# State-space stage of a decoder: sample order, table load, fp8 preparation and zero products rearranged

## The chip, the cores and the metric

The kernel runs on all 8 cores of one Trainium2 chip. Each core computes 2 of the 16 samples, and the cores exchange nothing. The time is the device time of the slowest core in microseconds.

## The reference

Two decoder layers over x of shape 16x128x256. The first layer has a state-space sublayer (that which is changed), a cross attention with 32 heads of 8, and an fp8 linear layer; the second a causal attention with 16 heads of 128, a WKV recurrence, and a gated ternary feed-forward. A residual and a layer norm stand behind each sublayer. The state-space sublayer is, cut to what matters:

```python
z, xBC, dt = split(u @ W_in)            # 512, 512 + 64 + 64, 4
xBC = silu(causal_dwconv(xBC, conv_w, conv_b))      # 4 taps
dt  = softplus(dt + dt_bias);  A = -exp(A_log)
L   = exp(segsum(dt * A))                # lower triangle, per head
y   = ((C @ B.T) * L * dt) @ x + D * x   # 4 heads of 128
y   = rmsnorm(y * silu(z)) * norm_w
out = layernorm(u + y @ W_out)
```

## The kernel before

Every engine has one instruction list, written by hand; waits on semaphores order the engines among each other. Each stage has a function per engine: `mamba_tensor`, `mamba_scalar`, `mamba_gpsimd`, `mamba_vector` for the state-space stage, then `cross_*`, then the rest. The samples are i = 0 and 1. All inputs are loaded by one queue (SP) in a fixed order.

The state-space stage, in the order of its data: PE forms the logits of dt for both samples (products of 4 columns into bank 7) and then the channel chunks, 128 channels by 256 positions each, both samples side by side (`channels(c)`, two products of 256 columns, L329). Chunk 4 holds B and C, the state chunk; chunks 0 to 3 hold x. ACT takes the logits through abs, relu, exp and ln under the table `natural_log_exp_and_others`, loads the table `exp_and_others` (L395), and copies each chunk with the last tap's weight (`channels_out`, L386). DVE adds the three other taps (L486), in the groups (4), (0, 1), (2, 3). ACT's tanh and a DVE operation make the silu: `bcT` from chunk 4 (L494), `u` from chunks 0 and 1 (L497) and 2 and 3 (L499, after the tanh in L420). POOL forms dt, dt * A and the input of the segment sums; PE sums these (L348), ACT takes the exp (`decay`). PE forms C B^T (L352), DVE masks it (L502) and forms four weighted 128x128 matrices per sample (`wm`, L507). PE transposes `u` (L361), ACT copies it (`xs_m`, L425) and scales it by D, a head at a time (`xd`, L428). PE multiplies `wm` and `xs_m` (L371). The gate z is a product of 512 columns per sample (`gate`, two halves, L333), ACT's tanh (`ez`, L402) and a DVE operation (`zg`, L511). DVE adds and multiplies (L514, L517) to `yg`, the gated output. ACT sums its squares (L434); PE transposes it (L309), ACT copies it (L436), PE projects it with `w_out` (L317), whose four parts ACT scaled by `norm_w` (L398). POOL forms the root mean square factor (L456, L458). DVE adds the residual (L524) and takes the statistics of the layer norm, POOL its power (L231, L234), DVE applies it (L239). Both samples go through most of these steps in one loop over i.

`prepare_fp8` is independent work for a later stage, in three calls on DVE: part 0 before the residuals (L1881 to L1886), part 1 (L1889) and the last part (L1892, L1894) each between a sample's statistics and its L239.

The cross attention begins with the transposes of x and its projections (`x_transposed`, `x_projected`, behind `context_keys` and `context_queries`, products on the context alone). DVE cuts keys and queries of the first half into bf16 parts (L904 to L913 for the keys, L922 to L930 for the queries), PE transposes them, and scores and maxima follow. `keep_busy(n, times)` issues products of 512 columns on a tile of zeros (`warm`, L221) whose result is unused; four of them stand in L804, behind the last transposes of queries and ahead of `maxima_transposed(0)`, which waits for DVE. The state-space stage has none.

Of the kernel before, what the change touches and what calls it, by code (L numbers as in the profile page):

```python
# [30 lines left out]
ACT = mybir.ActivationFunctionType  # L31
ALU = mybir.AluOpType
# [5 lines left out]
KD = D // 128  # L38
# [25 lines left out]
def decoder(nc, a):  # L64
    ctx = ExitStack()
    with ctx:
# [232 lines left out]
        GM_BANK = (7, 2)  # L299
# [3 lines left out]
        def chunk_psum(c):  # L303
            return bank[2 if c == 4 else 3 + c][:, 0:BT]

# [14 lines left out]
        def mamba_tensor(pe):  # L320
            pe.wait_ge(s_warm, 1)

# [9 lines left out]
            def gate(i, k):  # L332
                last = nc.tensor.matmul(bank[i][:, :], xT[:, k, i * T:(i + 1) * T], w_z[:, k, :], start=k == 0, stop=k == KD - 1)  # L333
                if k == KD - 1:
                    last.then_inc(m_z, 1)

            for i in range(B):
# [4 lines left out]
            channels(4).then_inc(m_bc, 1)  # L342
# [15 lines left out]
            pe.wait_ge(m_silu, 4)  # L358
            for i in range(B):
                for c in range(4):  # L360
                    last = nc.tensor.transpose(bank[3 + i][:, c * T:(c + 1) * T], u[:, c, i * T:(i + 1) * T], ident[:, :])  # L361
                last.then_inc(m_xs, 1)
            pe.wait_ge(m_dec, 2)
            gate(1, 0)
            for i in range(B):
                pe.wait_ge(m_xse, i + 1)
                pe.wait_ge(m_wm, 4 * i + 4)
                if i == 1:
                    gate(1, 1)
                for h in range(NH):  # L370
                    last = nc.tensor.matmul(bank[5 + i][:, h * 128:(h + 1) * 128], wm[:, i, h, :], xs_m[:, i, h * 128:(h + 1) * 128],  # L371
                                            start=True, stop=True)
                last.then_inc(m_y, 1)

        def mamba_scalar(act):
# [11 lines left out]

            act.wait_ge(m_lg, 1)
# [5 lines left out]
            nc.scalar.activation(dts[:, 3, :], dts[:, 2, :], ACT.Ln, bias=1.0).then_inc(m_sp, 1)  # L394
# [1722 lines left out]
```

## Time and profile before

| | us |
|---|---|
| median of 3 runs | 198.22 (197.85 to 199.16) |
| the profiled execution, measured | 197.86 |
| its slowest core, span | 196.1 (cores 193.6 to 196.1) |
| PE busy on that core | 169.7 (87%) |
| DVE busy | 129.6 (66%) |
| ACT busy | 101.1 (52%) |
| POOL busy | 51.1 (26%) |

The span runs from the first to the last instruction of a core. Busy time of PE is modelled and counts overlapping products once. The granted clock is the share of TensorE's pulses that a stretch got by the profiler's events; the pace at which equal products follow one another shows the clock too, 0.43 us for 256 columns of float32 at 1.2 GHz and 0.21 us at 2.4 GHz. Times in timelines are from the start of the span.

### The profile page before, as it was taken

The page shows a single profiled execution, that of the slowest core. Times are in us where ns is not written, and L with a number is a line of the kernel's source. Part 1 is how long each engine was busy: PE and PEld are TensorE (multiplying, and loading weights), DVE is VectorE, ACT ScalarE, POOL GpSimd, SP SyncE. Part 2 cuts the span into 40 slices and gives each one's busy share as a digit, 9 for nine tenths or more (in the row PEclk, how much of TensorE's full clock was granted, in tenths as well). Part 3 has the DMA queues.
Part 4 walks back from the last instruction along what each step waited for, and adds up shares of the span by engine and source line. Part 5 has one row for each costly group of instructions (what it writes and reads, how often), then busy time and mean ns, then how long its engine had stood idle before and what let it go on. Part 6 is the DMA issues. An engine that isn't in the chain of part 4 may idle for free.

```text
span 196.1 us, 3948 instructions; the slowest of 8 cores (193.6 to 196.1 us)
## 1 busy us (share of the span) xinstructions
PE 169.7 (87%) x1455; PEld 124.2 (63%) x1455; DVE 129.6 (66%) x374; ACT 101.1 (52%) x251; POOL 51.1 (26%) x112
## 2 busy tenths in 40 slices
PE   0998899886798987998979999999979998877980
PEld 0883686753456554677866979797949876443440
DVE  1069986978946688225182898868797247698873
ACT  3457861455856476246676577544343765060710
POOL 8340034589900011000010100001005055334711
PEclk9999999999969999999999999999999999999997
DMA  5999999960000003995011000000000000000000
GB/s 178 239 308 200 240 416 328 314 246 20 3 0 3 3 3 135 269 331 216 15 55 57 0 0 2 0 3 0 3 2 0 0 3 0 0 0 0 3 28 27
DMA packets 5667, 17.90 MB, mean 91 GB/s; under 512 B 784, under 2 KB 2960, under 8 KB 4880
## 3 DMA queue, kind: packets, MB, share of 16 engines
q1 hardware_dynamic: 5648, 17.64, 29.5%
q8 instruction: 12, 0.20, 0.4%
q14 instruction: 7, 0.06, 0.1%
HBM read 17.38 MB, written 0.26 MB: 90 GB/s over the span
## 4 chain that ended last, share of the span: by engine, by line
PE 58%; DVE 28%; ACT 6%; issue 4%; DMA 2%; POOL 2%; POOLq 0%; DVEq 0%
PE pair L1145 13%; PE pair L1158 8%; PE pair L1206 5%; PE pair L1169 3%; PE pair L1191 3%; PE pair L329 3%; PE pair L710 2%; DVE xw L486 2%; PE pair L662 2%; PE pair L719 2%; DVE work L971 2%; PE pair L317 2%; DMA first<-in_first 2%; PE pair L1471 2%; PE pair L1180 2%
## 5 line engine op out<-in xcount | busy, mean ns | idle before, releaser
L1145 PEld LDWEIGHTS pair<-work,big 128*128 128x128 f32 x256 | 30.3, 192 | 2.7 <-issue 2.6
L1145 PE MATMUL pair<-work,big 128*128 128x128 f32 x256 | 31.3, 275 | 0.0
L231 POOL TENSOR_SCALAR rstd<-mv 128x1 f32<-128x1 f32 x12 | 3.2, 268 | 88.3 <-DVE mv L227 88.2
L1273 DVE COPY work<-pair 128x256 f32<-128x256 f32 x16 | 6.8, 423 | 17.9 <-PE pair L1180 17.7
L1237 ACT ACTIVATE work<-work 128x128 f32<-128x128 f32 x32 | 12.6, 394 | 9.1 <-DVE work L1255 8.9
L1206 PE MATMUL pair<-big,work 128*128 128x256 f32 x64 | 16.6, 382 | 0.5 <-ACT work L1244 0.5
L971 DVE TENSOR_REDUCE work<-pair 128x4 f32<-128x640 f32 x16 | 12.8, 819 | 5.3 <-PE pair L719 5.2
L888 ACT ACTIVATE xw<-pair 128x512 f32<-128x512 f32 (+1 forms) x24 | 11.7, 524 | 8.8 <-PE pair L687 8.3
L1158 PE MATMUL pair<-big,work 128*128 128x512 f32 x32 | 15.8, 612 | 0.1
L221 PE MATMUL pair<-warm 128*128 128x512 bf16 x61 | 14.6, 379 | 0.0
L1255 DVE CUSTOM_DVE_ANT_0 work<-pair,mask_c 128x128 f32<-128x128 f32 x32 | 8.1, 287 | 9.4 <-PE pair L1169 9.2
L1244 ACT COPY work<-pair 128x256 f32<-128x256 f32 x16 | 6.0, 373 | 13.5 <-PE pair L1191 13.3
L1220 ACT ACTIVATE work<-pair 128x256 f32<-128x256 f32 x16 | 6.1, 381 | 12.0 <-PE pair L1145 12.0
L1206 PEld LDWEIGHTS pair<-big,work 128*128 128x128 f32 x64 | 10.9, 190 | 1.5 <-ACT work L1244 0.7
L1191 PE MATMUL pair<-work 128*128 128x128 f32 x64 | 10.2, 282 | 0.8 <-DVE work L1273 0.8
L486 DVE SCALAR_TENSOR_TENSOR xw<-pair,first,xw 128x250 f32<-128x250 f32 (+2 forms) x15 | 6.4, 472 | 6.8 <-ACT xw L386 6.7
L1191 PEld LDWEIGHTS pair<-work 128*128 128x128 f32 x64 | 9.1, 190 | 2.5 <-DVE work L1273 1.9
L1169 PE MATMUL pair<-work 128*128 128x128 f32 x64 | 10.0, 279 | 0.3 <-ACT work L1221 0.3
L868 ACT COPY big<-pair 64x512 bf16<-64x512 bf16 x14 | 8.1, 579 | 3.5 <-PE pair L725 3.3
L687 PE MATMUL pair<-big 128*128 128x128 bf16 (+1 forms) x128 | 7.8, 214 | 2.4 <-ACT xw L888 1.2
L221 PEld LDWEIGHTS pair<-warm 128*128 128x128 bf16 x61 | 5.8, 99 | 5.9
L1169 PEld LDWEIGHTS pair<-work 128*128 128x128 f32 x64 | 8.5, 192 | 1.4 <-ACT work L1221 1.2
(284 smaller groups left out, 373.9 us busy)
## 6 DMA issues: line engine op xcount, KB each, us to landing
big<-in_WQ SPq DMA_DIRECT2D x1, 2048.0 KB, 17.1
big<-in_WK SPq DMA_DIRECT2D x1, 2048.0 KB, 20.6
big<-in_WV SPq DMA_DIRECT2D x1, 2048.0 KB, 24.0
xw<-in_w SPq DMA_DIRECT2D x2, 1024.0 KB, 8.6
big<-in_WO SPq DMA_DIRECT2D x1, 2048.0 KB, 13.3
xw<-in_w SPq DMA_DIRECT2D x4, 256.0 KB, 3.2
big<-in_kM SPq DMA_DIRECT2D x1, 704.0 KB, 12.5
w_in<-in_W_x SPq DMA_DIRECT2D x1, 512.0 KB, 5.4
```

What stands on the lines that cost most here:

```text
L221: nc.tensor.matmul(bank[n][:, :], warm[:, 0:128], warm[:, :], start=True, stop=True)
L486: nc.vector.scalar_tensor_tensor(by_sample(cv[:, c, :])[:, :, s:T], by_sample(chunk_psum(c))[:, :, 0:T - s], conv_w[:, c, k:k + 1], by_sam ...
L868: nc.scalar.copy(qM[0:64, m, :, at], bankb[7][64 * m:64 * m + 64].rearrange("p (h t) -> p h t", t=T)[:, :, at]).then_inc(c_mte, 1)
L888: nc.scalar.activation(pT[s][kind][:, m].rearrange("p g j t -> p (g j t)"), bank[weight_bank(n, k)][:, 0:8 * width], ACT.Exp) .then_inc(c_ ...
L971: nc.vector.tensor_reduce(mx[:, i, 4 * s + unit, :].rearrange("p (j m) -> p m j", m=2), pair[score_pair(unit)][:, :, 0:2 * WINDOW].rearran ...
L1145: last = nc.tensor.matmul(bank[QK_BANK][:, (2 * w + hl) * T:(2 * w + hl + 1) * T], wqk_a[:, w, k, h * AE:(h + 1) * AE], a_xT[:, i, k, :], ...
L1158: last = nc.tensor.matmul(bank[VZ_BANK][:, :], a_xT[:, i, k, :], wv_a[:, k, 2 * m * AE:(2 * m + 4) * AE], start=k == 0, stop=k == 1)
L1169: last = nc.tensor.matmul(bank[S_BANK][:, hl * T:(hl + 1) * T], a_qk[:, u % 2, 0, hl, :], a_qk[:, u % 2, 1, hl, :], start=True, stop=True)
L1191: last = nc.tensor.matmul(bank[VZ_BANK][:, hl * T:(hl + 1) * T], a_v[:, (u // 2) % 2, 2 * (u % 2) + hl, :], a_pT[:, hl, :], start=True, st ...
L1206: last = nc.tensor.matmul(bank[O_BANK][:, 0:D], a_z[:, u % 2, hl, :], wo_a[:, h, :], start=h == 0, stop=h == AH - 1)
L1237: nc.scalar.activation(a_p[:, u % 2, hl, :], a_p[:, u % 2, hl, :], ACT.Exp, scale=-1.0, bias=a_m[:, u % 2, hl:hl + 1], accum_out=a_sum[:, ...
L1255: nc.vector.tensor_tensor_reduce(a_p[:, u % 2, hl, :], bank[S_BANK][:, hl * T:(hl + 1) * T], mask_c[:, hl, :], -1.0, -MASKED, ALU.add, ALU ...
```

## The change

In the state-space stage:

- PE: chunk 4 stands ahead of the logits. The gate of sample 0 follows chunks 0 to 3 directly, then the segment sums, then C B^T; the first half of gate 1 stands ahead of the transposes. The state products of sample 0 follow the transposes; then come the second half of gate 1, the transposes of sample 0's gated output and `context_keys(0)`, and only then the state products of sample 1. Several results have other banks.
- ACT: `channels_out(4)` stands ahead of the logits, the load of `exp_and_others` behind `channels_out(1)` instead of before `channels_out(4)`. The rest is ordered by sample: sample 0's copy and skips, then sample 1's copy and gate, squares and copy of sample 0, then the skips of sample 1. Two of the four scalings of `w_out` move to POOL.
- POOL: the two scalings; the powers of sample 0's layer norm ahead of sample 1's root mean square.
- DVE: sample 0 is masked, weighted and gated ahead of sample 1's weighting; `prepare_fp8` has four parts, called behind residual 0, behind L239 of sample 0, behind residual 1 and behind L239 of sample 1.

In the cross attention the zero products of L804 are ten instead of four. The arithmetic is the same. The diff, cut to its core:

```diff
-        GM_BANK = (7, 2)
+        GM_BANK, GATE_BANK, SEG_BANK, Y_BANK = (7, 2), (0, 6), (7, 1), (5, 1)
...
-                last = nc.tensor.matmul(bank[i][:, :], xT[:, k, i * T:(i + 1) * T], w_z[:, k, :], start=k == 0, stop=k == KD - 1)
+                last = nc.tensor.matmul(bank[GATE_BANK[i]][:, :], xT[:, k, i * T:(i + 1) * T], w_z[:, k, :], start=k == 0, stop=k == KD - 1)
                 if k == KD - 1:
                     last.then_inc(m_z, 1)
 
+            def segments(i):
+                pe.wait_ge(m_di, i + 1)
+                nc.tensor.matmul(bank[SEG_BANK[i]][:, :], gt[:, :], decay_in[:, i, :, :].rearrange("p a b -> p (a b)"), start=True, stop=True)\
...
+            def products(i):
...
+            def states(i):
...
+            channels(4).then_inc(m_bc, 1)
             for i in range(B):
                 for k in range(KD):
                     nc.tensor.matmul(logits[i], xT[:, k, i * T:(i + 1) * T], w_bcd[:, k, 2 * DS:], start=k == 0, stop=False)
                 last = nc.tensor.matmul(logits[i], ones[0:1, :], dt_bias[0:1, :], start=False, stop=True)
             last.then_inc(m_lg, 1)
-            channels(4).then_inc(m_bc, 1)
             pe.wait_ge(s_x_in, 16)
             for c in range(4):
                 channels(c).then_inc(m_x, 1)
-            for i in range(B):
-                pe.wait_ge(m_di, i + 1)
-                nc.tensor.matmul(bank[i][:, :], gt[:, :], decay_in[:, i, :, :].rearrange("p a b -> p (a b)"), start=True, stop=True)\
-                    .then_inc(m_seg, 1)
-            pe.wait_ge(m_silu, 2)
-            for i in range(B):
-                nc.tensor.matmul(bank[GM_BANK[i]][:, 0:T], bcT[0:64, 0, i * T:(i + 1) * T], bcT[0:64, 1, i * T:(i + 1) * T],
-                                 start=True, stop=True).then_inc(m_gm, 1)
             pe.wait_ge(s_z, 16)
-            pe.wait_ge(m_dec, 1)
             for k in range(KD):
                 gate(0, k)
+            pe.wait_ge(m_sp, 2)
+            for i in range(B):
+                segments(i)
+            pe.wait_ge(m_silu, 2)
+            pe.wait_ge(m_dec, 1)
+            for i in range(B):
+                products(i)
+            pe.wait_ge(m_conv, 15)
+            gate(1, 0)
             pe.wait_ge(m_silu, 4)
             for i in range(B):
                 for c in range(4):
                     last = nc.tensor.transpose(bank[3 + i][:, c * T:(c + 1) * T], u[:, c, i * T:(i + 1) * T], ident[:, :])
                 last.then_inc(m_xs, 1)
+            states(0)
+            gate(1, 1)
+            gated_transposed(pe, 0)
+            pe.wait_ge(s_ctx, 16)
+            pe.wait_ge(s_kv, 16 * KV_LOADS)
+            context_keys(0)
             pe.wait_ge(m_dec, 2)
-            gate(1, 0)
-            for i in range(B):
-                pe.wait_ge(m_xse, i + 1)
-                pe.wait_ge(m_wm, 4 * i + 4)
-                if i == 1:
-                    gate(1, 1)
-                for h in range(NH):
-                    last = nc.tensor.matmul(bank[5 + i][:, h * 128:(h + 1) * 128], wm[:, i, h, :], xs_m[:, i, h * 128:(h + 1) * 128],
-                                            start=True, stop=True)
-                last.then_inc(m_y, 1)
+            states(1)
...
+            channels_out(4)
             act.wait_ge(m_lg, 1)
...
+            channels_out(0)
+            channels_out(1)
             nc.scalar.preload_act_table_set("exp_and_others")
...
-            channels_out(4)
-            channels_out(0)
             act.wait_ge(m_conv, 3)
             nc.scalar.activation(ev[:, 4, :], cv[:, 4, :], ACT.Tanh).then_inc(m_th, 1)
-            channels_out(1)
             channels_out(2)
+            channels_out(3)
+            gate_out(0)
+            act.wait_ge(m_conv, 9)
+            nc.scalar.activation(ev[:, 0:2, :], cv[:, 0:2, :], ACT.Tanh).then_inc(m_th, 1)
+            decay_out(0)
             act.wait_ge(s_rows, 16 * ROW_LOADS)
             scaled_out(0)
-            channels_out(3)
-            act.wait_ge(m_conv, 9)
-            nc.scalar.activation(ev[:, 0:2, :], cv[:, 0:2, :], ACT.Tanh).then_inc(m_th, 1)
-            for i in range(B):
-                act.wait_ge(m_seg, i + 1)
-                nc.scalar.activation(decay[:, i, :, :].rearrange("p a b -> p (a b)"), bank[i][:, :], ACT.Exp).then_inc(m_dec, 1)
-                scaled_out(1 + i)
             act.wait_ge(m_conv, 15)
             nc.scalar.activation(ev[:, 2:4, :], cv[:, 2:4, :], ACT.Tanh).then_inc(m_th, 1)
-            scaled_out(3)
-            gate_out(0)
-            for i in range(B):
-                act.wait_ge(m_xs, i + 1)
-                nc.scalar.copy(xs_m[:, i, :], bank[3 + i][:, :]).then_inc(m_xse, 1)
-            for i in range(B):
-                for h in range(NH):
-                    nc.scalar.activation(xd[:, i, h * 128:(h + 1) * 128], bank[3 + i][:, h * 128:(h + 1) * 128], ACT.Identity,
-                                         scale=d_row[:, h:h + 1]).then_inc(m_xd, 1)
+            decay_out(1)
+            scaled_out(1)
+            inputs_out(0)
+            skip_out(0)
+            inputs_out(1)
             gate_out(1)
-            for i in range(B):
-                act.wait_ge(m_yg, i + 1)
-                act.wait_ge(m_sq, i)
-                nc.scalar.activation(sq, yg[:, i, :], ACT.Square, accum_out=ms[:, i, 0:1]).then_inc(m_sq, 1)
-                act.wait_ge(m_yt, i + 1)
-                nc.scalar.copy(ygT[:, i, :, :].rearrange("p a b -> p (a b)"), bank[i][:, :]).then_inc(m_yte, 1)
+            squared(0)
+            gated_out(0)
+            skip_out(1)
+            squared(1)
+            gated_out(1)
...
             nc.gpsimd.tensor_copy(k_pairs[:, :, 6 * XD:6 * XD + 3], k_pos.unsqueeze(1).to_broadcast([128, 4 * XG, 3])).then_inc(c_pos, 1)
+            pool.wait_ge(s_first, 16)
+            pool.wait_ge(s_rows, 16 * ROW_LOADS)
+            for k in range(2, 4):
+                nc.gpsimd.tensor_scalar(w_out[:, k, :], w_out[:, k, :], norm_w[:, k:k + 1], None, ALU.mult).then_inc(s_wout, 1)
             for i in range(B):
                 pool.wait_ge(m_sq, i + 1)
                 nc.gpsimd.tensor_scalar(ms[:, i, 1:2], ms[:, i, 0:1], 1.0 / DI, 4 * SSM_EPS, ALU.mult, ALU.add).then_inc(m_rs, 1)
                 pool.wait_ge(m_rs, 2 * i + 1)
                 nc.gpsimd.tensor_tensor(ms[:, i, 2:3], ms[:, i, 1:2], half[:, 0:1], ALU.pow).then_inc(m_rs, 1)
-            for i in range(B):
                 ln_power(pool, "mamba", i)
...
-            prepare_fp8(dve, 0)
...
-                prepare_fp8(dve, 1 + i)
-                ln_apply(dve, "mamba", i)
+
+            masked(0)
+            weighted(0)
+            gate_made(0)
+            masked(1)
+            gated(0)
+            weighted(1)
+            gate_made(1)
+            gated(1)
+            residual(0)
+            prepare_fp8(dve, 0)
+            ln_apply(dve, "mamba", 0)
+            prepare_fp8(dve, 1)
+            residual(1)
+            prepare_fp8(dve, 2)
+            ln_apply(dve, "mamba", 1)
+            prepare_fp8(dve, 3)
...
-            gated_transposed(pe, 0)
-            pe.wait_ge(s_ctx, 16)
-            pe.wait_ge(s_kv, 16 * KV_LOADS)
-            context_keys(0)
             gated_projected(pe, 0)
...
-            keep_busy(7, 4)
+            keep_busy(7, 10)
...
                 nc.vector.tensor_copy(s_x[:, 0:1], s_xb[:, :]).then_inc(s_fp8, 1)
+            elif part == 1:
                 dve.wait_ge(s_fp8, 2)
                 nc.vector.tensor_scalar(w8t[:, :], w8m[:, :], 120.0, None, ALU.is_ge).then_inc(s_fp8, 1)
                 nc.vector.reciprocal(s_x[:, 1:2], s_x[:, 0:1]).then_inc(s_fp8, 1)
                 nc.vector.tensor_tensor(s_x[:, 2:3], s_x[:, 0:1], s_w[:, :], ALU.mult).then_inc(s_fp8, 1)
-            elif part == 1:
+            elif part == 2:
                 dve.wait_ge(s_fp8, 5)
                 nc.vector.scalar_tensor_tensor(w8m[:, :], w8t[:, :], -8.0, bits, ALU.mult, ALU.add).then_inc(s_fp8, 1)
```

`segments`, `products` and `states` hold the bodies that stood in the loops; so do the new helpers of ACT and DVE (`gate_out`, `decay_out`, `inputs_out`, `skip_out`, `squared`, `gated_out`, `masked`, `weighted`, `gate_made`, `gated`, `residual`). `context_keys` and `context_queries` are moved without a change.

## Rows read from the trace of the kernel before

**Rows 1.** All cores: span, mean granted TensorE clock.

```profile
core 4: 196.1 us, clock 0.986
...
core 6: 193.6 us, clock 0.996
```

**Rows 2.** Chain of waits of core 4: start us, us, what, instructions.

```profile
13.52 2.03 DVE xw L486 x5
...
25.08 0.73 ACT xw L434 x2
...
26.52 1.96 PE pair L317 x8
...
31.70 0.49 DVE res L524
...
34.49 0.22 DVE tok L904
```

**Rows 3.** Timeline of core 4, PE, 7 to 19 us (start us, us).

```profile
7.40 2.08 PE L329 MATMUL pair<-first 128*128 128x256 f32 x4
...
9.26 5.55 PE L329 MATMUL pair<-first,w_in 128*128 128x256 f32 x16
...
17.10 1.98 PE L333 MATMUL pair<-w_in,first 128*128 128x512 f32 x4
```

**Rows 4.** Timeline of core 3, PE, 6 to 16 us.

```profile
9.47 4.50 PE L329 MATMUL pair<-first,w_in 128*128 128x256 f32 x16
```

**Rows 5.** Timeline of core 4, 8 to 24 us, ACT and DVE.

```profile
8.31 1.28 ACT L395 ACT_TABLE_LOAD   x1
...
18.81 0.63 ACT L420 ACTIVATE xw<-xw 128x512 f32<-128x512 f32 x1 [0.83 <-DVE xw L486]
...
19.74 0.58 ACT L402 ACTIVATE work<-pair 128x512 f32<-128x512 f32 x1
...
20.51 1.14 DVE L507 SCALAR_TENSOR_TENSOR work<-work 128x128 f32<-128x128 f32 x4
...
21.87 2.19 ACT L428 ACTIVATE xw<-pair,first 128x128 f32<-128x128 f32 x8
```

**Rows 6.** Timeline of core 4, 24 to 36 us, PE, DVE and POOL.

```profile
24.20 1.05 PE L371 MATMUL pair<-xw,work 128*128 128x128 f32 x8
...
24.35 0.69 DVE L517 TENSOR_TENSOR xw<-xw,work 128x512 f32<-128x512 f32 x1
...
26.35 0.69 DVE L517 TENSOR_TENSOR xw<-xw,work 128x512 f32<-128x512 f32 x1
...
27.48 0.43 DVE L1884 TENSOR_SCALAR xw<-big 128x512 f32<-128x512 uint8 x1
...
28.18 0.56 POOL L458 TENSOR_TENSOR work<-work,half 128x1 f32<-128x1 f32 x1
...
30.99 0.41 DVE L239 TENSOR_SCALAR x_res<-res,mv,rstd 128x256 f32<-128x256 f32 x1 [0.72 <-POOL rstd L234]
...
32.78 0.66 DVE L1892 SCALAR_TENSOR_TENSOR w8b<-xw,big 128x512 bf16<-128x512 f32 x1
...
33.35 0.16 DVE L1894 TENSOR_SCALAR eu<-first 128x2 f32<-128x2 f32 x1
...
35.36 0.43 POOL L925 TENSOR_TENSOR xw<-xw,tok 128x128 f32<-128x128 f32 x1
```

**Rows 7.** Line L231 over the whole span: duration ns min/median/max.

```profile
L231 POOL TENSOR_SCALAR rstd<-mv x12: 192/192/539, 29.8 to 192.6; 128x1 f32<-128x1 f32 x12
```

**Rows 8.** Timeline of core 4, PE, 44 to 48 us.

```profile
44.96 1.03 PE L221 MATMUL pair<-warm 128*128 128x512 bf16 x4
...
47.71 0.62 PE L725 MATMUL pair<-identb,tok 128*128 128x128 bf16 x8 [1.72 <-DVE tok L991]
```

**Rows 9.** Windows of core 3, PE (us, PE busy (x), granted clock, DMA share, GB/s).

```profile
48.50:52.00 3.50, 3.50 (x64) 0.54 0.02 5
```

**Rows 10.** Windows of core 4, PE.

```profile
53.50:57.50 4.00, 3.67 (x57) 0.58 0.00 0
```

More of the change, by code:

```diff
@@ L304, in chunk_psum, with context_keys, context_queries @@
             return bank[2 if c == 4 else 3 + c][:, 0:BT]
+        def context_keys(i):
+            for k in range(KD):
+                nc.tensor.matmul(bank[PJ_BANK[i]][:, D:D + 128], c_T[:, i, k, :], wkv_x[:, 0, k, :], start=k == 0, stop=k == 1)
+        def context_queries(i):
+            for k in range(KD):
+                nc.tensor.matmul(bank[PJ_BANK[i]][:, 0:D], c_T[:, i, k, :], wq_x[:, k, :], start=k == 0, stop=False)
         def gated_transposed(pe, i):
@@ L386, in channels_out, with scaled_out, gate_out, decay_out @@
                 nc.scalar.activation(cv[:, c, :], chunk_psum(c), ACT.Identity, scale=conv_w[:, c, 3:4], bias=conv_b[:, c:c + 1]).then_inc(m_tap, 1)
+            def scaled_out(k):
+                nc.scalar.activation(w_out[:, k, :], w_out[:, k, :], ACT.Identity, scale=norm_w[:, k:k + 1]).then_inc(s_wout, 1)
+            def gate_out(i):
+                act.wait_ge(m_z, i + 1)
+                nc.scalar.activation(ez[:, i, :], bank[GATE_BANK[i]][:, :], ACT.Tanh, scale=0.5).then_inc(m_ez, 1)
+            def decay_out(i):
+                act.wait_ge(m_seg, i + 1)
+                nc.scalar.activation(decay[:, i, :, :].rearrange("p a b -> p (a b)"), bank[SEG_BANK[i]][:, :], ACT.Exp).then_inc(m_dec, 1)
+            def inputs_out(i):
+                act.wait_ge(m_xs, i + 1)
+                nc.scalar.copy(xs_m[:, i, :], bank[3 + i][:, :]).then_inc(m_xse, 1)
+            def skip_out(i):
+                for h in range(NH):
+                    nc.scalar.activation(xd[:, i, h * 128:(h + 1) * 128], bank[3 + i][:, h * 128:(h + 1) * 128], ACT.Identity,
+                                         scale=d_row[:, h:h + 1]).then_inc(m_xd, 1)
+            def squared(i):
+                act.wait_ge(m_yg, i + 1)
+                act.wait_ge(m_sq, i)
+                nc.scalar.activation(sq, yg[:, i, :], ACT.Square, accum_out=ms[:, i, 0:1]).then_inc(m_sq, 1)
+            def gated_out(i):
+                act.wait_ge(m_yt, i + 1)
+                nc.scalar.copy(ygT[:, i, :, :].rearrange("p a b -> p (a b)"), bank[i][:, :]).then_inc(m_yte, 1)
+            channels_out(4)
             act.wait_ge(m_lg, 1)
@@ L499, in mamba_vector, with masked, weighted @@
             nc.vector.scalar_tensor_tensor(u[:, 2:4, :], ev[:, 2:4, :], 1.0, cv[:, 2:4, :], ALU.add, ALU.mult).then_inc(m_silu, 1)
-            for i in range(B):
+            def masked(i):
                 dve.wait_ge(m_gm, i + 1)
                 nc.vector.tensor_tensor(gm[:, i, :], bank[GM_BANK[i]][:, 0:T], le[:, :], ALU.mult).then_inc(m_gme, 1)
+            def weighted(i):
                 dve.wait_ge(m_dec, i + 1)
@@ L517, in mamba_vector, with residual @@
                 nc.vector.tensor_tensor(yg[:, i, :], xd[:, i, :], zg[:, i, :], ALU.mult).then_inc(m_yg, 1)
-            prepare_fp8(dve, 0)
-            for i in range(B):
+            def residual(i):
                 dve.wait_ge(m_o, i + 1)
@@ L748, in queries_transposed @@
                 pairs_transposed(Q_BANK[n], n // 2, n % 2, c_qt)
-            def context_keys(i):
-                for k in range(KD):
-                    nc.tensor.matmul(bank[PJ_BANK[i]][:, D:D + 128], c_T[:, i, k, :], wkv_x[:, 0, k, :], start=k == 0, stop=k == 1)
-            def context_queries(i):
-                for k in range(KD):
-                    nc.tensor.matmul(bank[PJ_BANK[i]][:, 0:D], c_T[:, i, k, :], wq_x[:, k, :], start=k == 0, stop=False)
             def x_transposed(i):
```

21 lines of the change are left out of this document (13 added, 8 removed).

## Prediction

> **What bounds the kernel now.** I read four views in this order. The list of cores first: core 4 sets the end, and core 6, with the same instructions, needs 2.5 us less [rows 1]. The difference is TensorE's clock, so any change has to be judged on a slow core. Then the chain of waits of core 4 [rows 2]: in the first stage it runs on DVE from 13.52 (the convolution taps of chunks 0 and 1), reaches the squares of sample 0's gated output at 25.08, the output products at 26.52, the residual of sample 1 at 31.70 and the first cut of the keys (L904) at 34.49. Nothing in this chain waits for a DMA. From L904 on, the next stages follow one another on DVE and PE, so what moves L904 moves the end by as much. Third the timelines [rows 3 to 6], from which the new order is laid out by hand. Last the granted clock further on [rows 9, 10].
>
> Sums are made on core 4's span of 196.1 us; the measured time of that execution is 197.86 us and the median of three 198.22, so a shift found in the trace is added to 198.22.
>
> **Front: chunk 4 ahead of the logits.** PE does the same products in another order. Chunk 4 took PE from 7.40 to 9.26, chunks 0 to 3 follow at 9.26 [rows 3]. In the new order chunk 4 stands before the logits, and chunks 0 to 3 start at 9.26 as before. DVE idles until then, and its taps of chunk 4 move into that idle time. The run of DVE that counts starts at 13.52 because it waits for ACT's copy of chunk 1 [rows 2], which waits for chunk 1's products. These do not move. Gain: nothing.
>
> **The table load** takes 1.28 us [rows 5]. It moves behind chunk 1's copy, that is to about 13.5 to 14.8. Behind it stand the tanh of chunk 4 (to 15.2) and the copies of chunks 2 and 3 (to 15.8 and 16.35). DVE wants them after its five taps and at the end of the two products behind these, at 15.5, 16.4 and 16.8 (13.52 plus 2.03, plus 0.85 of the two state products, plus one tap). Each is in time by 0.3 to 0.6 us. Cost: nothing; without that cover, 0.3 us or more.
>
> **Gate of sample 0 ahead of the segments.** Chunks 0 to 3 leave PE free at 14.65 (9.26 plus 5.55, less the 0.16 by which the modelled end of a product passes the start of the next). The gate's two products take 1.98 [rows 3], so ACT starts its tanh at 16.67. A 128x512 operation of ACT costs 0.58, back to back about 0.5 [rows 5]: gate, tanh of chunks 0 and 1, decay and one scaling end at 18.57. The tanh of chunks 2 and 3 (L420) started at 18.81, when the taps were done. It stays there with 0.24 us in hand. The two scalings that go to POOL are hidden: by the nearest row (128x128 in 0.43 us [rows 6]) two of 128x256 cost between 0.9 and 1.7 us, POOL is idle from about 14 to 25, and they are wanted at 26.3.
>
> **Sample 0 first.** From 20.2 on: masked, four weighted products on DVE (20.51 to 21.65 [rows 5]), PE's state products 21.8 to 22.85 (1.05 [rows 6]), meanwhile ACT's copy and four skips (half of the 2.19 us of L428 [rows 5]) until 22.5. The two 0.69 us operations of DVE [rows 6] then end at 24.30. Before they ended at 25.04 (24.35 plus 0.69 [rows 6]). Gain for sample 0: 0.74 us.
>
> It isn't carried on. Sample 1 pays: its weighted products (1.14) start at 24.3 and end at 25.4; its state products therefore run 25.45 to 26.5; ACT does gate 1, squares (0.73 [rows 2]) and the copy of sample 0 first, and its four skips end only at 26.65. So sample 1's gated output ends at 26.65 plus twice 0.7, 28.08, against 27.04 (26.35 plus 0.69 [rows 6]): 1.04 later. On PE the output products of sample 0 stand behind the state products of sample 1 and start at 26.35 against 26.52 [rows 2]; the residual of sample 0 stands behind sample 1's gated output on DVE, which is just done. Gain left of sample 0: 0.17 us. For sample 1: squares from 28.1, copy to 29.4, output products 29.45 to 31.4, which alone would allow the residual (31.70 before [rows 2]) at 31.45.
>
> **What stands before that residual.** Two things. POOL now does layer norm 0 first and the root mean square of sample 1 behind it. Layer norm 0 ends at 30.8 (0.17 earlier than before), then 0.2 plus 0.56 [rows 6] and gaps give 31.65. And DVE has part 1 of the fp8 preparation there, three instructions of which the largest is 0.43 (L1884), 0.55 in all: 30.82 plus 0.41 (L239) [rows 6] plus 0.55 is 31.75. The lower end is so 31.75. For the upper end: L231, twelve times in the span, takes up to 0.54 us (at 29.8, beside part 1 of the preparation, and at 33, beside L1892) and 0.19 at the median [rows 6, 7]; two POOL operations each stretched by 0.35 give 32.35. I take 31.95, nearer to the lower end, since only one of them lies beside a long DVE operation: +0.25 us (+0.05 to +0.65).
>
> The Trainium skill (SBUF — State Buffer, section "SBUF: two separate sides") says that VectorE and GpSimd share a port pair under an exclusive lock and that the loser blocks for the whole instruction. The trace agrees, with L231 at 0.54 against 0.19 [rows 7]. By that rule strictly, both moved POOL operations block and the sum is 0.4 us higher than with my value.
>
> **The last part of the preparation.** Writing w8b (L1892, 0.57 to the next start) and L1894 (0.16) [rows 6] stood in DVE's wait for POOL. The new fourth call stands behind the layer norm of sample 1 and ahead of L904, in no wait: +0.73 us. L904 then starts at 34.49 + 0.25 + 0.73 = 35.47. Bounds for the whole: +0.5 if sample 1's gated output comes 0.3 earlier than laid out, +1.4 at the upper end.
>
> **Six more zero products.** Four take 1.03 us, ended at 45.99, and PE then idled 1.72 us until 47.71 [rows 8]. Six more cost 1.3 us, inside that idle time. Cost: nothing; 0.4 us of cover is left.
>
> **Sum:** 198.22 + 0.25 + 0.73 = 199.2 us.
>
> **The clock.** On core 4 the 256-column products start every 0.43 us at first and every 0.21 us later, that is at 1.2 and 2.4 GHz. Sixteen of them in 5.55 us means nine slow ones and a rise at 13.2; core 3 has 4.50 us, four slow ones and a rise at 11.3 [rows 3, 4], 5.8 and 3.7 us after its first such product. The logits' products of four columns before it did not bring it on. The second piece is a fall to the lower level for about 3.5 us: core 4 has 0.58 at 53.5 to 57.5, core 3 has 0.54 at 48.5 to 52 [rows 9, 10]. Core 6 has none, with a mean of 0.996 [rows 1]. Of the 2.5 us between cores 4 and 6 I give about 1.0 to the earlier rise and 1.5 to the fall.
>
> **Rivals.**
> - The fall goes (0.12). The extra zero products lie in the idle time ahead of it. For it: core 3's fall comes right behind this idle time. Against: core 4's comes 6 us behind it, after a stretch at 51 to 54 that is thin itself, and is not touched. 199.2 - 1.5 = 197.7.
> - An earlier rise (0.06). Chunk 4's wide products begin at 4.5, and a rise 3.7 to 5.8 us after that comes at 8.2 to 10.3: chunk 1 then ends 1.2 to 1.7 us earlier and the time is 197.7. Against it: 3 us of logits lie between. The Trainium skill (TensorE: Matmul & The Clock Gate, "Part 1: The HAM clock gate") says that the throttled clock is the default and activity releases it; this rival takes chunk 4 for such activity.
> - A later rise, the slower rival (0.15). If only the long run counts, it now begins at 9.26 instead of 7.40 and the rise comes at 13.0 to 15.1. At 15.1 fourteen of sixteen are slow, chunk 3 ends 0.95 later, and less the 0.24 in hand L420 is 0.7 late: 199.9. If all sixteen and the gate run slow it is 202.3 (chunk 3 at 16.1, the gate's products twice 1.7 us). Slower by 1% (200.2) needs a rise after 15.7.
> - Sample 0's lead is kept, and the fall is gone (0.09). If PE's output products of sample 0 can go ahead with its lead of 0.74 and part 3 of the preparation is covered: 198.2 - 0.7 - 1.5 = 196.0. Against it: the orders on PE and DVE as written.
> - The forecast, with a rise up to 15: 0.58, its own range 198.7 to 199.9.
>
> **The numbers.** About 1% (2 us) is what a measurement of this kernel can tell from no change. Within it lie the forecast, the lost fall and the earlier rise: 0.76. Slower: 0.15. Faster: 0.09. The range takes in 197.7 with 0.3 to spare and 199.9 with 0.5, and leaves out the last-named case and most of the slow one.
>
> **What would show it.** L904 at 35.2 to 35.9 on a slow core, with two DVE instructions of w8b right before it; sample 0's gated output at about 24.3 and sample 1's at 28.1; the residual of sample 1 at 31.75 to 32.35; L420 at 18.8 (later, if the clock rises late); the idle time before L725 near 0.4 us; a fall at about 54 still there. The prediction is wrong if L904 is not late, or if the clock of the slowest core is 1.0 from 47 to 60.

## The result, and the profile after

The changed kernel takes 200.0 us (median of 7 runs, 199.42 to 200.81), the kernel before in the same comparisons 198.11 us. The ratio is 1.0093, with a 95% interval of 1.0062 to 1.0123: by the ratio 1.8 us slower. The forecast was 199.2 us. In some executions, of either kernel, the cores of a die have a much lower granted clock and take 5 to 10% longer; medians and counts below leave these executions out. The profiled execution has these spans and clocks (list of cores):

```profile
core 1: 198.2 us, clock 0.983
core 2: 197.4 us, clock 0.986
...
core 4: 195.5 us, clock 0.995
...
core 7: 196.3 us, clock 0.997
```

Before, the cores ended between 193.6 and 196.1 us [rows 1], now between 195.5 and 198.2. There are still two sorts: four cores with a mean clock of 0.986 or less end last (mean 197.6), four with 0.994 or more end at a mean of 195.9.

The chain of waits of core 1, the slowest (start us, us, what, instructions); its first stage answers to [rows 2]:

```profile
8.87 6.14 PE pair L336 x16
...
30.88 0.84 POOL work L497
31.82 0.49 DVE res L567
...
34.60 0.68 DVE w8b L1939
35.28 0.39 DVE eu L1941
35.67 0.13 DVE tok L950
```

The long run of 256-column products takes 6.14 us where the timeline of core 4 before had 5.55 [rows 3]. POOL's L497, the power in sample 1's root mean square, is new in front of the residual of sample 1 (31.82). The last part of the fp8 preparation (34.60 and 35.28) stands in front of the key cut. The timeline of the same core, which answers to [rows 6] (start us, us):

```profile
21.66 1.13 PE L357 MATMUL pair<-xw,work 128*128 128x128 f32 x8 [0.49 <-DVE work L547]
...
22.83 0.69 DVE L557 TENSOR_TENSOR xw<-pair,xw 128x512 f32<-128x512 f32 x1 [0.52 <-PE pair L357]
...
24.17 1.13 DVE L547 SCALAR_TENSOR_TENSOR work<-work 128x128 f32<-128x128 f32 x4
...
25.48 1.15 ACT L426 ACTIVATE xw<-pair,first 128x128 f32<-128x128 f32 x4
...
26.72 0.69 DVE L557 TENSOR_TENSOR xw<-pair,xw 128x512 f32<-128x512 f32 x1 [0.83 <-ACT xw L426]
27.45 0.69 DVE L560 TENSOR_TENSOR xw<-xw,work 128x512 f32<-128x512 f32 x1
...
30.88 0.83 POOL L497 TENSOR_TENSOR work<-work,half 128x1 f32<-128x1 f32 x1
...
31.82 0.48 DVE L567 SCALAR_TENSOR_TENSOR res<-pair,work,x_res 128x256 f32<-128x256 f32 x1 [0.38 <-POOL work L497]
...
33.06 0.54 POOL L231 TENSOR_SCALAR rstd<-mv 128x1 f32<-128x1 f32 x1 [1.35 <-DVE mv L227]
...
34.60 0.68 DVE L1939 SCALAR_TENSOR_TENSOR w8b<-xw,big 128x512 bf16<-128x512 f32 x1
34.60 1.04 POOL L968 CAST tok<-xw 128x384 bf16<-128x384 f32 x1 [0.37 <-ACT xw L899]
...
35.20 0.47 DVE L1941 TENSOR_SCALAR eu<-first 128x2 f32<-128x2 f32 x1
...
35.58 0.21 DVE L950 CAST tok<-xw 128x128 bf16<-128x128 f32 x1
```

Core 1's first product starts at 4.20, where core 4 before had 4.50. So that the two can be compared, the table counts from the tanh of chunks 2 and 3 (L420 before, L460 after):

| from the tanh of chunks 2 and 3, us | before | laid out | after |
|---|---|---|---|
| sample 0's gated output done | 6.23 | 5.49 | 5.57 |
| sample 1's gated output done | 8.23 | 9.27 | 9.46 |
| residual of sample 1 | 12.89 | 13.14 | 13.14 |
| key cut | 15.68 | 16.66 | 16.90 |

All eight cores have 12.89 and 15.68 before, and 13.14 and 16.9 after, within 0.02 us. From the key cut to the end of a core without a fall of the clock it is 160.0 to 160.3 us, as before (160.0 to 160.1), so what moves the cut moves the end of these cores by as much. Ahead of the tanh the cores differ: from a core's first product to its tanh it was 13.5 to 14.3 us before (mean 14.05), and is 13.9 to 14.6 after (mean 14.35).

The fall of the clock is still there on core 1 (first view) and not on core 4 (second view; windows, columns as in [rows 9]):

```profile
54.00:58.00 4.00, 3.20 (x53) 0.60 0.00 0
58.00:62.00 4.00, 4.00 (x73) 0.54 0.01 4
```

```profile
54.00:58.00 4.00, 3.42 (x80) 1.00 0.00 0
58.00:62.00 4.00, 3.43 (x79) 1.00 0.01 4
```

On core 1 it lasts twice as long as on core 4 before: shares of 0.60 and 0.54 over 4 us each make 6.9 us at the lower level, a share of 0.58 over 4 us [rows 10] makes 3.4. From the key cut to its end core 1 takes 162.6 us, core 4 before took 161.6. On these two slowest cores the tanh comes at 18.68 and 18.81, so in this pair of executions the 2.1 us between the spans are 1.2 at the hand-over, 1.0 behind the cut, and nothing ahead of the tanh.

### The profile page after: what moved, and what is told of

It reads as the page before. It is cut to its first block, busy times and chain, and to the rows that moved or that the text cites. A ratio compares the mean times of both kernels' runs of the same rounds, so it can differ in the third digit from the quotient of the medians.

```text
span 198.2 us, 3962 instructions; the slowest of 8 cores (195.5 to 198.2 us)
## 1 busy us (share of the span) xinstructions
PE 173.0 (87%) x1461; PEld 125.3 (63%) x1461; DVE 130.2 (66%) x374; ACT 100.0 (50%) x249; POOL 53.4 (27%) x114
## 4 chain that ended last, share of the span: by engine, by line
PE 60%; DVE 25%; ACT 5%; issue 4%; POOL 3%; DMA 2%; POOLq 0%; DVEq 0%
PE pair L1191 13%; PE pair L1204 8%; PE pair L1252 5%; PE pair L336 4%; PE pair L1215 3%; PE pair L1237 3%; PE pair L768 3%; PE pair L720 2%; PE pair L777 2%; PE pair L783 2%; DMA first<-in_first 2%; PE pair L1517 2%; DVE work L1017 2%; PE pair L1226 2%; DVE stats L225 2%
## 5 line engine op out<-in xcount | busy, mean ns | idle before, releaser
L231 POOL TENSOR_SCALAR rstd<-mv 128x1 f32<-128x1 f32 x12 | 3.0, 246 | 91.6 <-DVE mv L227 91.4
L1252 PE MATMUL pair<-big,work 128*128 128x256 f32 x64 | 16.6, 382 | 0.5 <-ACT work L1290 0.5
L1017 DVE TENSOR_REDUCE work<-pair 128x4 f32<-128x640 f32 x16 | 12.9, 820 | 6.1 <-PE pair L777 6.0
L221 PE MATMUL pair<-warm 128*128 128x512 bf16 x67 | 15.9, 379 | 0.0
L1290 ACT COPY work<-pair 128x256 f32<-128x256 f32 x16 | 6.0, 372 | 13.4 <-PE pair L1237 13.2
L221 PEld LDWEIGHTS pair<-warm 128*128 128x128 bf16 x67 | 6.4, 99 | 6.6
## 6 DMA issues: line engine op xcount, KB each, us to landing
big<-in_WQ SPq DMA_DIRECT2D x1, 2048.0 KB, 16.6
```

The lines of the kernel that those rows point to most:

```text
L221: nc.tensor.matmul(bank[n][:, :], warm[:, 0:128], warm[:, :], start=True, stop=True)
L1017: nc.vector.tensor_reduce(mx[:, i, 4 * s + unit, :].rearrange("p (j m) -> p m j", m=2), pair[score_pair(unit)][:, :, 0:2 * WINDOW].rearran ...
L1252: last = nc.tensor.matmul(bank[O_BANK][:, 0:D], a_z[:, u % 2, hl, :], wo_a[:, h, :], start=h == 0, stop=h == AH - 1)
```

## The experiments

Each was compared with the kernel before on the same chip; the experiments were run on three chips, so that a difference between two of them is less certain than the ratios. A core counts as one with a fall when its mean clock in a run is under 0.990. The kernel before had 147 such cores of 264 on the chip of b_front, b_fill10, b_both and a_undo3, and half or a little more on the two others (60 of 120, 88 of 160); the changed kernel had 26 of 56. Labels with a_ start from the changed kernel, those with b_ from the kernel before. All times from the tanh are those of the profiled execution, the same on its eight cores within 0.03 us.

**1. The fp8 preparation back in its places (a_prep).**

```diff
+            prepare_fp8(dve, 0)
+            prepare_fp8(dve, 1)
             residual(0)
-            prepare_fp8(dve, 0)
+            prepare_fp8(dve, 2)
             ln_apply(dve, "mamba", 0)
-            prepare_fp8(dve, 1)
             residual(1)
-            prepare_fp8(dve, 2)
+            prepare_fp8(dve, 3)
             ln_apply(dve, "mamba", 1)
-            prepare_fp8(dve, 3)
```

> The changed kernel, with the fp8 preparation back where it stood: its first two parts ahead of residual 0, the third behind the statistics of residual 0, the last behind those of residual 1 and ahead of L239. Theory (the last part delays the key cut): from the start of L239 of sample 1 to the key cut it took 1.31 us on core 1 of the changed kernel and 0.33 before; here it takes 0.33 again and the time falls by about 1.0 us against the changed kernel. Rival (the key cut is late because of the clock or of sample 1's gated output alone): the key cut keeps its distance from the residual of sample 1 within 0.3 us, and the time falls by less than 0.3 us.

Measured: 200.02 us, ratio 1.0099 (1.0066 to 1.0132). The key cut follows L239 by 0.33 us again, as the theory had it. But the residual of sample 1 came at 13.81 instead of 13.14, so that the cut comes at 16.6, only 0.3 us earlier. The time did not fall by the expected 1.0 us; 0.3 us are less than the interval can show. Timeline of core 4:

```profile
28.17 0.69 DVE L560 TENSOR_TENSOR xw<-xw,work 128x512 f32<-128x512 f32 x1
28.78 0.42 DVE L1927 TENSOR_SCALAR big<-w 128x512 uint8<-128x512 uint8 x1
...
29.30 0.43 DVE L1931 TENSOR_SCALAR xw<-big 128x512 f32<-128x512 uint8 x1
...
29.77 0.48 DVE L567 SCALAR_TENSOR_TENSOR res<-pair,work,x_res 128x256 f32<-128x256 f32 x1
...
33.21 0.48 DVE L567 SCALAR_TENSOR_TENSOR res<-pair,work,x_res 128x256 f32<-128x256 f32 x1 [0.57 <-POOL work L497]
```

Before, the first parts ran while DVE waited for the output products. With sample 1's gated output 1.2 us later (it ends at 28.86 here) that wait is gone, and the same instructions push the residual of sample 0 back. Of 0.98 us at the cut, 0.67 is given back.

**2. The order of the samples undone (a_order).**

```diff
-            gate_made(0)
             masked(1)
-            gated(0)
             weighted(1)
+            gate_made(0)
+            gated(0)
             gate_made(1)
             gated(1)
```

and on PE `states(1)` ahead of `gated_transposed(pe, 0)`, on ACT `inputs_out(1)` ahead of `skip_out(0)` and `skip_out(1)` ahead of `gate_out(1)`.

> The changed kernel, with the order of the samples undone on DVE, ACT and PE: both samples weighted ahead of the gating of sample 0, both state products ahead of the transposes of sample 0, both skips ahead of gate 1. Theory (the order by sample opens two gaps on DVE, 0.52 and 0.83 us on core 1, where before there was none): sample 1's gated output ends 8.2 us after the start of the tanh of chunks 2 and 3 as before, instead of 9.46, sample 0's at 6.2 instead of 5.57; the residual of sample 1 is about 0.4 us later than sample 1's output alone would allow, because POOL and the fp8 part stand there too, and comes 0.3 to 0.8 us earlier than in the changed kernel; the time falls by 0.3 to 0.8 us. Rival (sample 0's lead pays): the time rises by 0.3 us or more, the residual of sample 0 being late.

Measured: 200.03 us, 1.0093 (1.0057 to 1.0128). Sample 1's gated output ends at 8.16, 1.3 us earlier, and the residual comes at 13.2, no earlier at all; the cut comes at 17.2, 0.3 us later, as L1939, beside POOL's casts, takes 0.99 us here instead of 0.68. My expectation of 0.3 us or more was wrong. Timeline of core 3:

```profile
26.24 0.69 DVE L560 TENSOR_TENSOR xw<-xw,work 128x512 f32<-128x512 f32 x1
...
31.03 0.83 POOL L497 TENSOR_TENSOR work<-work,half 128x1 f32<-128x1 f32 x1
...
31.97 0.48 DVE L567 SCALAR_TENSOR_TENSOR res<-pair,work,x_res 128x256 f32<-128x256 f32 x1 [0.39 <-POOL work L497]
```

The residual waits for L497, which POOL does behind layer norm 0. That layer norm did not move.

**3. POOL's order undone (a_pool).** The second loop over the samples stands ahead of `ln_power` again.

> The changed kernel with POOL's order as before: the root mean square of both samples ahead of sample 0's layer norm. Theory (POOL's order is what sample 1's residual waits for last, and PE's output products end 0.2 us ahead of it): the residual starts at the end of the output products, 12.9 to 13.0 us behind the tanh of chunks 2 and 3 instead of 13.14; the time falls by 0.2 us, which is under what the interval shows. Rival (POOL's order also delays layer norm 0 now, as it waits for the squares of sample 1): the first L239 comes later and x_T with it, the time is the same or 0.3 us higher.

Measured: 199.66 us, 1.0073 (1.0047 to 1.0099). The residual comes at 12.94, the cut at 16.72: the 0.2 us of the theory.

**4. All three undone (a_undo3).**

> The changed kernel with three parts undone together: the order of the samples on DVE, ACT and PE, POOL's order of sample 1's root mean square and sample 0's layer norm, and the places of the fp8 preparation. What stays is the front (chunk 4, table load, gate 0 ahead of the segments), two scalings on POOL and the ten zero products. Theory (each part alone gained nothing, because the two others still stood at the residual of sample 1 or behind it): from the tanh of chunks 2 and 3 to the residual of sample 1 12.9 us as before instead of 13.14, to the key cut 15.7 instead of 16.9, and the time 1.0 to 1.4 us under the changed kernel. Rival (a fourth part holds the residual): 13.1 or more to the residual and less than 1.0 us gained to the key cut.

Measured: 198.64 us, 1.0018 (0.9993 to 1.0044). The residual comes at 12.89, the cut at 15.68, as before, and 1.36 us of 1.8 are back. The rival (a fourth part) is out. The three parts cover for one another, so that taking away one alone showed little.

**5. The last part of the preparation alone, in the kernel before (b_last).**

```diff
-                prepare_fp8(dve, 1 + i)
+                if i == 0:
+                    prepare_fp8(dve, 1)
                 ln_apply(dve, "mamba", i)
+            prepare_fp8(dve, 2)
```

> The kernel before with one edit: the last part of the fp8 preparation (w8b and one small instruction) behind L239 of sample 1 instead of ahead of it. Theory: it stands in front of the key cut and in nobody's wait; the power of layer norm 1 on POOL gains 0.3 us because its first instruction no longer runs beside w8b, the key cut comes 0.97 - 0.35 = 0.6 us later, and so do the spans of the cores with and without a fall. Rival (the cut is not on the path that sets the end): spans the same within 0.2 us.

Measured: the key cut at 16.32 instead of 15.68, +0.64. The cores without a fall end at a mean of 194.90 us, against 194.35 for the kernel before beside it. Timeline of core 3:

```profile
33.24 0.19 POOL L231 TENSOR_SCALAR rstd<-mv 128x1 f32<-128x1 f32 x1 [2.00 <-DVE mv L227]
...
34.43 0.68 DVE L1894 SCALAR_TENSOR_TENSOR w8b<-xw,big 128x512 bf16<-128x512 f32 x1
...
34.97 0.51 POOL L924 CAST tok<-xw 128x384 bf16<-128x384 f32 x1 [0.90 <-ACT xw L855]
35.03 0.47 DVE L1896 TENSOR_SCALAR eu<-first 128x2 f32<-128x2 f32 x1
...
35.42 0.21 DVE L906 CAST tok<-xw 128x128 bf16<-128x128 f32 x1
```

L231 takes 0.19 us here, as w8b no longer runs beside it. L1896 takes 0.47 instead of 0.16 beside POOL's casts, which is what I had left out. The time, 198.27 us, ratio 0.998 (0.995 to 1.0009), does not show the 0.6 us: the slowest cores are those with a fall, and these did not end later (mean 195.53 us, against 195.61 beside it), though I had expected it of them too. Why they did not stays open; the one of them in the profile took 161.3 us from the cut, where those before took 161.4 to 161.8.

**6. The logits again ahead of chunk 4 (a_front).**

```diff
-            channels(4).then_inc(m_bc, 1)
             for i in range(B):
...
             last.then_inc(m_lg, 1)
+            channels(4).then_inc(m_bc, 1)
```

with `channels_out(4)` likewise on ACT.

> The changed kernel, with the logits again ahead of chunk 4 on PE and ACT, and the table load left where the change put it. Theory (the products of chunk 4 in front of the logits do not count towards the rise of TensorE's clock, which so comes later behind the start of the long run): chunks 0 to 3 take 5.1 us at the mean of the cores instead of 5.95, the tanh of chunks 2 and 3 comes 14.0 us after the first product instead of 14.35, and the time falls by 0.2 to 0.4 us. Rival (the clock's rise has nothing to do with it): both distances stay within 0.1 us at the mean of the eight cores.

Measured: 198.18 us, 1.0008 (0.998 to 1.0036), 1.8 us under the changed kernel. Chunks 0 to 3 take 5.21 us at the mean of the cores against 5.95, and the tanh comes at 14.14 against 14.35, so the theory's 0.2 us are there. The other 1.6 are not in this stage: the cut stays at 16.9. They go with the falls. List of cores:

```profile
core 1: 196.4 us, clock 0.994
...
core 5: 196.2 us, clock 0.996
```

Only 7 of 80 cores had a fall. Without it this kernel's cores end at a mean of 195.5, where those of the kernel before end at 194.2 beside it: late by the hand-over.

**7. Chunk 4 ahead of the logits in the kernel before (b_front).** The same edit the other way round.

> The kernel before with one edit: chunk 4 ahead of the logits on PE, and its copy ahead of them on ACT. Theory (chunk 4's products in front do not bring on the rise of TensorE's clock, and the long run of products begins 1.9 us later): the rise comes up to 1.8 us later on some cores, the tanh of chunks 2 and 3 comes 0.3 us later at the mean and a core that falls to the lower clock at about 54 us is as frequent or more; the time rises by 0.3 to 1.5 us. Rival (what the logits-first form of the changed kernel gained came from something else in that kernel, such as the table load): same time within 0.3 us, same distance from the first product to the tanh.

Measured: 198.01 us, 0.9998 (0.9974 to 1.0023); 49 of 96 cores with a fall. The long run takes 6.1 us at the mean, and the tanh comes 14.25 us after the first product at the mean, with the same latest core as before (14.3). On three cores of its profile (1, 2 and 6) the fall comes at 49 to 50, behind the idle time. The rival holds for the time: by itself this edit costs nothing that the interval can show. By the rows of core 2 below it costs where the gate of sample 0 stands ahead of the tanh; no run moves the gate alone.

**8. Four zero products again (a_fill4).**

> The changed kernel with four zero products again instead of ten. Theory (they lie in PE's idle time and do not touch the fall of the clock at 54 to 58 us): as many cores fall (4 of 8, more or less), the distance from the key cut to the end of a core without a fall stays 160.1 us, the time is the same within 0.3 us. Rival 1 (they prevent a fall at 47 to 52): a core or two fall there. Rival 2 (they bring on the longer fall of 6 us seen on core 1 in the changed kernel, or hold up DVE's maxima): the time falls by 0.5 us or more.

Measured: 200.08 us, 1.0117 (1.0074 to 1.016), and 34 of 40 cores with a fall instead of 26 of 56. On two cores of the profile it comes at 50, right behind the idle time, as on core 3 before [rows 9]. Windows of core 1:

```profile
50.00:52.00 2.00, 2.00 (x28) 0.50 0.03 8
54.00:58.00 4.00, 3.25 (x72) 1.00 0.00 0
```

Rival 1 is right. The six more products hold that fall off: it is in the profiles of three of the four kernels with four zero products (six of 32 cores) and on no core of the ten profiles with ten.

**9. Ten zero products in the kernel before (b_fill10).**

> The kernel before with ten zero products instead of four. Theory (they end the fall at 47 to 52 us, and seem to make the later one rarer: 34 of 40 cores were at the lower mean clock in the changed kernel with four, 26 of 56 with ten): fewer than a third of the cores have a mean clock under 0.990, where before it was half of them, and the time falls by 0 to 1 us. Rival (no influence on the fall at 54, which lies 6 us behind them): half of the cores, same time within 0.3 us.

Measured: 30 of 96 cores with a fall instead of over half, and 198.55 us, 1.0013 (0.9986 to 1.0041): no gain. In every run at least one core fell, and that one is the time.

**10. and 11. Four more in the thin stretch ahead of the fall (b_both, a_lull).** b_both has the ten as well.

```diff
                 scores_t(pe, n, 3)
+                if n == 0:
+                    keep_busy(7, 1)
...
                 scores_t(pe, n, 4)
+                if n == 0:
+                    keep_busy(7, 1)
                 scores_t(pe, n, 5)
+                if n == 0:
+                    keep_busy(7, 2)
```

> The kernel before with ten zero products instead of four and four more in the thin stretch of PE at 51 to 54 us (one behind the fourth score product of the first half, one behind the fifth, two behind the sixth). Theory (the fall at 54 comes from PE's thin work ahead of it): no core falls at 54, all cores end at the 193.6 to 194.3 us of those that did not fall before, perhaps 0.3 us later where a zero product is in the way; the time is 196.5 us, 1.5 under the kernel before. Rival (the fall has another cause, or only moves on to a later place): half of the cores keep a mean clock under 0.990 and the time is 198 or more.

> The changed kernel with four more zero products in the thin stretch of PE ahead of the fall (one behind the fourth score product of the first half, one behind the fifth, two behind the sixth). Theory (what the changed kernel loses beside its late key cut is the fall of the clock): no core has a mean clock under 0.990, where 26 of 56 had, the key cut stays 16.9 us behind the tanh of chunks 2 and 3, the time is 198.3 us, 1.7 under the changed kernel, and no core ends earlier than those without a fall in it (195.5). Rival (the later rise or the later hand-over costs as much by itself): the falls go and the time stays above 199.3.

Measured: b_both 196.91 us, 0.9933 (0.9911 to 0.9954), none of 96 cores with a fall; a_lull 198.45 us, 1.0011 (0.9984 to 1.0038), none of 80. The thin stretch and the fall on core 4 of the kernel before:

```profile
50.50:54.00 3.50, 2.26 (x58) 1.00 0.02 5
```

and windows of core 3 of b_both, its second slowest:

```profile
52.00:56.00 4.00, 3.73 (x70) 1.00 0.00 0
56.00:60.00 4.00, 3.97 (x100) 1.00 0.01 4
```

So the fall costs the kernel before 1.3 us (1.6 us against b_fill10, which differs by the four products alone) and the changed one 1.5 us, and with the fall gone from both the change costs 1.5 us. Each of these differences is uncertain by some 0.7 us, going by the intervals. The four products without the six were not tried in the kernel before.

**12. A kernel that takes all of it (b_best).** b_both, with the last part of the fp8 preparation moved behind DVE's copies of the first keys.

> The kernel before with ten zero products instead of four, four more at 51 to 54 us (this alone gave 196.9 us), and the last part of the fp8 preparation moved behind the copies of the first keys, where DVE idled 1.16 us. Theory: POOL's first power instruction of layer norm 1 takes 0.2 instead of 0.54 us, the key cut comes 0.35 us earlier, and the time is 196.5 us. Rival (in the new place it delays the first maxima, or meets POOL's cuts of queries): the key cut is earlier but the end is not, 196.9 us or more.

Measured: 196.93 us, 0.9922 (0.9895 to 0.9949). Faster than both kernels, not faster than b_both. Timeline of core 5:

```profile
32.31 0.19 POOL L231 TENSOR_SCALAR rstd<-mv 128x1 f32<-128x1 f32 x1 [2.00 <-DVE mv L227]
...
33.18 0.41 DVE L239 TENSOR_SCALAR x_res<-res,mv,rstd 128x256 f32<-128x256 f32 x1 [0.96 <-POOL rstd L234]
...
33.80 0.23 DVE L911 CAST tok<-xw 128x128 bf16<-128x128 f32 x1 [0.21 <-ACT xw L859]
...
38.57 0.91 DVE L1900 SCALAR_TENSOR_TENSOR w8b<-xw,big 128x512 bf16<-128x512 f32 x1
```

L231 takes 0.19 us and L239 comes 0.35 us earlier, as expected. But the cut (L911) comes at 15.63, 0.05 earlier: it now waits for ACT's copy of the keys. The rival's result held, by another cause than it gave.

## Why the prediction was right or wrong

The change is slower by 0.9%, by the mechanism given (the key cut comes later), and the two steps below that put work on the path are seen in the trace. The median moved by 1.8 us where I gave 1.0. The terms that were too small: the last part of the preparation, by 0.24 us, and the stretch ahead of the tanh, which I put at nothing and which took 0.3 us or more. What is left, 0.2 us or less, I put down to the fall; that is a remainder and not shown, as the intervals are wider.

**The hand-over.** From the tanh to the residual the layout by hand is met to 0.01 us (13.14). That it is so close is in part luck: the 0.2 us for slow operations on POOL were a choice between two bounds, and L231 took 0.28 and L497 0.83. Sample 0's lead of 0.7 us is there and isn't carried on, because sample 1 pays for it: DVE had no gap between the masks and the last gated output before, and now waits 0.52 us for PE's state products and 0.83 us for ACT's skips (L557 at 22.83 and 26.72). The residual of sample 1 waits for L497, as laid out with +0.25.

**"+0.73 us" for the last part was mis-sized.** It measured 0.97. L1939 and L1941 in the timeline above run against POOL's cast L968, which took 1.04 us instead of 0.59, and L1941 took 0.47 instead of 0.16. L497 at 30.88 took 0.83 instead of 0.57 beside L1931. The term went by rows from a place without such a neighbour. The Trainium skill (SBUF — State Buffer, "SBUF: two separate sides") says that the loser of the shared port pair blocks until the other's instruction is over. The trace agrees for L1941, which ends 0.03 us behind L968 (35.67 and 35.64); L968 itself, begun with L1939, took 0.45 us longer than before, less than L1939's 0.68.

**"It stays there with 0.24 us in hand" failed**, on the cores with a late rise. Core 2, chunks 0 to 3, then DVE's last taps, then ACT:

```profile
8.97 6.37 PE L336 MATMUL pair<-first,w_in 128*128 128x256 f32 x16
```

```profile
16.23 2.42 DVE L524 SCALAR_TENSOR_TENSOR xw<-pair,first,xw 128x250 f32<-128x250 f32 x6
```

```profile
17.09 0.60 ACT L414 ACTIVATE work<-pair 128x512 f32<-128x512 f32 x1 [1.10 <-PE pair L340]
...
18.58 0.51 ACT L410 ACTIVATE w_out<-w_out,first 128x256 f32<-128x256 f32 x1
18.98 0.63 ACT L460 ACTIVATE xw<-xw 128x512 f32<-128x512 f32 x1
```

The taps end at 18.65, the tanh starts at 18.98, because ACT came to it by way of the gate (L414), which waited for PE. The rise of the clock, by the same working as before, lies at 12.9 to 14.6 us on the eight cores, where it was at 11.1 to 13.2. The rival "a later rise" came true in its condition, at a lower price: +0.3 us on the mean core and on the latest one. Over more profiles it is somewhat more: from the first product to the tanh the five kernels with the front as before take 13.99 us at the mean, the seven with the changed front 14.45. The products of chunk 4 at 4.2 us, in front of the logits, did not bring the rise on; the rival "an earlier rise" is refuted. The Trainium skill (TensorE: Matmul & The Clock Gate, "Part 1: The HAM clock gate") says that activity releases the throttled clock; by the trace the rise did not come behind chunk 4's products but 3 to 5.6 us into the long run.

**The fall.** I had priced it at 1.5 us and held it for a matter of where the idle time lies. Whether a core falls at 53 to 56 goes with when its clock rose. I took, for each core of ten profiled kernels (before, after, a_prep, a_order, a_pool, a_undo3, a_front, b_front, b_last and b_fill10, 80 cores), the time from the rise to the transposes that end the thin stretch. The rise is read from the pace of the long run, as before, to about 0.2 us. There are 29 falls at that place (a_fill4 has four more, at the same distance). All came 40.8 to 40.9 us after the rise, on cores where that stretch ended 40.2 to 41.2 us after it. Of the cores where it ended more than 41.25 or less than 40.0 us after it none fell there, and of those between, all but one did (core 7 of the changed kernel, at 41.15, which at that accuracy is on the edge). Of the 24 cores of b_both, a_lull and b_best, thirteen lie between 40.2 and 41.2, and none fell: the four products do not work by shifting this distance. In a_front, where the rise is early and the stretch late, it was 41.9 to 43.2 us on all eight; in the profile before 40.7 to 42.6, in the profile after 40.6 to 42.5. What decides this I can't say from these runs; that the fall needs the stretch to be thin is shown by b_both and a_lull.

**Six more zero products cost nothing**, as said (core 1 after):

```profile
45.93 2.32 PE L221 MATMUL pair<-warm 128*128 128x512 bf16 x10
48.68 0.51 PE L783 MATMUL pair<-identb,tok 128*128 128x128 bf16 x6 [0.42 <-DVE tok L1037]
```

0.42 us of cover is left, 0.4 was laid out. They do end the early fall, which I had not costed, and that gains nothing as long as one core of eight falls later. The two scalings on POOL took up to 2.09 us (forecast 0.9 to 1.7), in idle time. The rivals "the fall goes" and "sample 0's lead is kept" are refuted.

The sum as measured: 0.25 and 0.97 at the hand-over, 0.3 to 0.5 ahead of the tanh, together 1.5 to 1.7. The 1.5 us between a_lull and b_both agree with it, and so do the cores without a fall over all runs: they end at a mean of 195.8 us, where those of the kernel before end at 194.1 to 194.4.

## What to carry to other kernels

Where an engine has no gap over a stretch (DVE here), finishing one sample first only moves work of the other behind waits; look at what the engine does at its new gaps. Undo coupled parts of a change together before calling one of them harmless: here three parts, taken away one by one, gave 0 to 0.3 us and together 1.4. On several cores the time is that of the worst one: a clock fall that hits half of the cores costs all of it, as long as some core has it in every execution.

## What was not expected of the hardware

- Four products of zeros (512 columns each, at 52.8, 53.4 and 54.0 us on core 3 of b_both) in a stretch where PE worked in pieces took the fall from 30 of 96 cores (b_fill10) to none of 96 (b_both), and the time from 198.55 to 196.91 us; in the changed kernel from 26 of 56 cores to none of 80.
- Whether that stretch costs a core its clock goes with where the rise was, 40 us earlier: on the 29 cores with the fall the rise lay at 12.3 to 15.2 us, and the fall stood to it within 0.2 us.
- A POOL cast of 0.59 us took 1.04 us, and a DVE operation on 128x2 elements 0.47 instead of 0.16 us, when they met.
